# x seeded into PSUM by ScalarE and new layouts of the scratch tensors in a two-layer convolution kernel

**Trace summary.** One profiled execution on the slowest core, in us unless ns is written; L12 is line 12 of the kernel. 1 busy time (PEld: TensorE's weight loads), 2 busy tenths in 40 slices (PEclk: granted clock), 3 DMA queues, 4 the chain that ended last, 5 costly groups with the idle time before them and its releaser, 6 DMA issues.

```text
span 4841.9 us, 39775 instructions
## 1 busy us (share of the span) xinstructions
PE 3802.2 (79%) x12644; PEld 1643.9 (34%) x12644; DVE 3324.7 (69%) x4760; ACT 1750.5 (36%) x2430; POOL 400.0 (8%) x428
## 2 busy tenths in 40 slices
PE   3346649987889749987889848988798949997887
PEld 2004413322444313332444413333344413432222
DVE  2344439987767638987767746989677726897665
ACT  1453227775111027776111025778011104571000
POOL 0000000001211000000212000000211100002221
PEclk9668879998999879998999978999899979998888
DMA  5883378887989868878888867878888853357888
GB/s 170 320 321 115 90 247 275 267 284 274 334 319 339 304 222 298 281 275 279 325 316 320 335 210 277 288 251 313 296 319 329 328 181 108 111 203 280 334 340 334
DMA packets 361453, 1308.72 MB, mean 270 GB/s; under 512 B 36646, under 2 KB 71462, under 8 KB 295710
## 3 DMA queue, kind: packets, MB, share of 16 engines
q1 hardware_dynamic: 226078, 869.92, 52.4%
q10 hardware_dynamic: 135168, 436.26, 23.9%
HBM read 840.47 MB, written 465.58 MB: 270 GB/s over the span
## 4 chain that ended last, share of the span: by engine, by line
PE 51%; DMA 14%; DVE 10%; issue 8%; ACT 5%; ACTq 1%; POOL 1%; SPq 0%; DVEq 0%; POOLq 0%
PE bank L692 11%; PE bank L660 9%; PE bank L623 7%; DMA Y<-proj_d 5%; DMA Z<-gate_d 5%; PE bank L695 4%; PE bank L641 4%; PE bank L644 3%; DVE ring L1266 3%; PE bank L547 3%; PE bank L579 2%; PE bank L587 2%; PE bank L569 2%; DMA Z<-pool_d 2%; PE bank L560 2%
## 5 line engine op out<-in xcount | busy, mean ns | idle before, releaser
L692 PE MATMUL bank<-Z,wup 128*128 128x512 f32 x2048 | 998.8, 630 | 153.1 <-DVE ring L1266 63.4
L1266 DVE TENSOR_TENSOR ring<-ring,bank 128x1024 f32<-128x1024 f32 x512 | 601.6, 1216 | 402.7 <-PE bank L695 391.2
L623 PE MATMUL bank<-Z,wpool 128*128 128x512 f32 x1024 | 506.5, 618 | 155.0 <-issue 104.3
L692 PEld LDWEIGHTS bank<-Z,wup 128*128 128x128 f32 x2048 | 399.6, 201 | 648.2 <-issue 500.4
L714 ACT ACTIVATE Z<-ring 128x2048 bf16<-128x2048 f32 x256 | 487.8, 1905 | 208.7 <-ACT Z L721 79.2
L547 PE MATMUL bank<-ring,wproj 128*32 128x512 f32 x2048 | 307.2, 727 | 222.1 <-DMA ring<-in_x 162.8
L996 DVE TENSOR_TENSOR Z<-ring 128x1024 f32<-128x1024 f32 x256 | 312.3, 1220 | 241.8 <-DMA ring<-in_x 239.6
L660 PE MATMUL bank<-Y,taps 128*128 128x512 f32 x1040 | 473.4, 597 | 4.3 <-ACT Y L837 4.3
L918 POOL TENSOR_TENSOR Y<-Y,Z 128x512 f32<-128x512 f32 x128 | 162.1, 1266 | 3132.2 <-DMA Z<-gate_d 3132.2
L623 PEld LDWEIGHTS bank<-Z,wpool 128*128 128x128 f32 x1024 | 196.1, 196 | 459.2 <-issue 378.8
L641 PE MATMUL bank<-Y,wscan 128*128 128x512 f32 x512 | 306.9, 681 | 19.4 <-ACT Y L834 19.4
(11 more groups left out here) (163 smaller groups left out, 4429.8 us busy)
## 6 DMA issues: line engine op xcount, KB each, us to landing
ring<-in_x SPq DMA_DIRECT2D x512, 1024.0 KB, 8.7
out<-ring ACTq DMA_DIRECT2D x256, 1024.0 KB, 10.8
Z<-pool_d SPq DMA_DIRECT2D x256, 512.0 KB, 5.1
pool_d<-Z SPq DMA_DIRECT2D x128, 512.0 KB, 4.4
proj_d<-Z ACTq DMA_DIRECT2D x128, 256.0 KB
sum_d<-Z SPq DMA_DIRECT2D x128, 256.0 KB, 4.9
gate_d<-Z ACTq DMA_DIRECT2D x128, 256.0 KB, 4.7
Z<-sum_d ACTq DMA_DIRECT2D x128, 256.0 KB, 5.5
```

What stands on the lines that cost most here:

```text
L623: mm(dst, wpool[:, h, o * P:(o + 1) * P], pl[j % 2][:, h, :], start=h == 0, stop=False)
L692: mm(bank[:, 2 * pair[e] + m, :], wup[:, h * P:(h + 1) * P], up[p % 2][:, a:a + 512], start=True, stop=False)
L1266: tt(xv, xv, bank[:, 2 * pair:2 * pair + 2, :].rearrange("p k n -> p (k n)"), ALU.add).then_inc(s["added"], 1)
```

**Old kernel.**

| | us |
|---|---|
| median of 3 runs (4839.52 to 4848.91) | 4839.96 |
| the profiled execution's own time | 4843.75 |
| its span | 4841.9 |
| TensorE busy in the span | 3802.2 |
| VectorE busy | 3324.7 |
| ScalarE busy | 1750.5 |
| GpSimd busy | 400.0 |
| the additions of x on VectorE (L1266, 512 of them) | 601.6 |

**Reference program.**

```python
# layer 0
xp = jnp.einsum('bchw,mc->bmhw', x, w_in)                  # 256 -> 16 channels
fs = jnp.fft.fftshift(jnp.fft.fft2(xp, norm='ortho'), axes=(-2, -1))
enh = (jnp.abs(fs) + EPS) * gain[None] * jnp.exp(1j * jnp.angle(fs))
x_enh = jnp.fft.ifft2(jnp.fft.ifftshift(enh, axes=(-2, -1)), norm='ortho').real
x = x + jnp.einsum('bmhw,cm->bchw', x_enh, w_out)
# layer 1
y = (x - mu) * lax.rsqrt(var + EPS) * gn_w + gn_b          # mu, var over one image
y = y.reshape(B, C, h, 2, w, 2).mean(axis=(3, 5))
y = jnp.einsum('oc,bchw->bohw', w_in, y)
y, gate = y[:, :128], y[:, 128:]
y = silu(depthwise_conv3x3(y, w_dw))
y = 0.5 * (bidir_scan_of_rows(y) + bidir_scan_of_columns(y)) * sigmoid(gate)
y = jnp.einsum('oc,bchw->bohw', w_out, y)
out = x + jax.image.resize(y, (B, C, H, W), method='bilinear')
```

**Patch.**

- Setup's gain chunks are computed inside stage A, one before each of the first 17 projections (ScalarE's tanh likewise); their loads, the finishing on VectorE and the round trip of one row through DRAM are placed in A too, and the engines no longer wait for them before A.
- The 32 projected channels lie in DRAM as blocks of 32 x 4 x 32 x 512, in the order in which they are written. The enhanced images, the statistics loads, the stores of the split sums and the loads of the enhanced part go by access patterns in which the outermost dimension is larger, or the rows longer; one of the two statistics loads becomes two. Weights are permuted to match, and the Fourier matmuls read every second column of their stationary operand.
- In stage E ScalarE copies x into a pair of PSUM banks before the matmuls, which accumulate onto it; then ScalarE copies the pair back to the ring's slot. VectorE's addition is gone. A tile's store is issued after its two copies and after the first seed of the tile two further on.

```diff
-        proj_d = scratch("proj_d", [B, 2 * CM, PIX])
+        proj_d = scratch("proj_d", [B, 32, 4, 2 * CM, 512])
...
-            pairs = [(fwd[:, :, :], t["fwd"].rearrange("(t p) n -> p t n", p=P)),
+            pairs = [(fwd[:, :, :], t["fwd"].rearrange("(p t) n -> p t n", t=2)),
...
-            for n in range(NSLOT // 16):
+
+            def load_basis(n):
                 if n >= 2:
                     sp.wait_ge(s["gain_ps"], n - 1)
                 sp.dma_start(basis[n % 2], t["basis"][:, 16 * n:16 * n + 16, :]).then_inc(s[f"basis_in{n % 2}"], 16)
+            load_basis(0)
+            load_basis(1)
...
-                sp.dma_start(img[c % 4], proj_d[b, c, :].rearrange("(t p n) -> p t n", t=2, p=P)).then_inc(s[f"img_in{c % 4}"], 16)
+                sp.dma_start(img[c % 4], proj_d[b, :, :, c, :].rearrange("p k (t n) -> (p k) t n", t=2)).then_inc(s[f"img_in{c % 4}"], 16)
...
+                        if a % 2 and 2 <= a // 2 + 2 < GCHUNKS:
+                            load_basis(a // 2 + 2)
+                        if a == 2 * GCHUNKS + 5:
+                            move_rowb()
...
-                        for dst, src in ((xe_t[it % 2], xe_d[b]), (xq_t[it % 2], proj_d[b, CM:2 * CM])):
-                            sp.dma_start(dst, src.rearrange("m (g n) -> g m n", g=8)[:, :, it * 1024:(it + 1) * 1024])\
-                              .then_inc(s[f"st_in{it % 2}"], 16)
+                        sp.dma_start(xe_t[it % 2], xe_d[b].rearrange("m (g n) -> (m g) n", g=8)[:, it * 1024:(it + 1) * 1024])\
+                          .then_inc(s[f"st_in{it % 2}"], 16)
+                        second = proj_d[b, :, :, CM:2 * CM, :].rearrange("(g q) k m n -> q k m g n", q=4)[it // 2]
+                        for j in range(2):
+                            sp.dma_start(xq_t[it % 2][:, j * 512:(j + 1) * 512], second[2 * (it % 2) + j]).then_inc(s[f"st_in{it % 2}"], 16)
...
-                        sp.dma_start(ps_d[b, i].rearrange("m (g n) -> g m n", g=8), part[src]).then_inc(s["ps_out"], 16)
+                        sp.dma_start(ps_d[b, i].rearrange("m (g n) -> (m g) n", g=8), part[src]).then_inc(s["ps_out"], 16)
...
-                            last = mm(bank[:, 6, tx * SIDE:(tx + 1) * SIDE], img[c % 4][:, ty, tx * P:(tx + 1) * P], fwd[:, ty, :],
+                            last = mm(bank[:, 6, tx * SIDE:(tx + 1) * SIDE], img[c % 4][:, ty, tx::2], fwd[:, ty, :],
...
+                        if p < GCHUNKS:
+                            gain_chunk(p)
+                        if p == GCHUNKS:
+                            mix_weights()
                         project(b, p)
...
-                            if 2 * u + e >= 3:
-                                pe.wait_ge(s["added"], 2 * u + e - 2)
+                            pe.wait_ge(s["x_seeded"], 2 * u + e + 1)
                             for m in range(2):
                                 a = e * 1024 + m * 512
-                                mm(bank[:, 2 * pair[e] + m, :], wup[:, h * P:(h + 1) * P], up[p % 2][:, a:a + 512], start=True, stop=False)
+                                mm(bank[:, 2 * pair[e] + m, :], wup[:, h * P:(h + 1) * P], up[p % 2][:, a:a + 512], start=False, stop=False, skip_group_check=True)
                         for r in range(4):
                             g32 = slice(32 * r, 32 * r + 32)
                             last = mm(bank[:, 2 * pair[r // 2] + r % 2, :], wxe[g32, p % 2, h * P:(h + 1) * P], xe_c[p // 2 % 2][g32, :],
-                                      start=False, stop=True)
+                                      start=False, stop=True, skip_group_check=True)
...
-                act.dma_start(proj_d[b, :, p * 2048:(p + 1) * 2048].rearrange("m (k n) -> k m n", k=4), pstage[q]).then_inc(s[f"proj_out{q}"], 16)
+                act.dma_start(proj_d[b, p].rearrange("k m n -> (k m) n"), pstage[q]).then_inc(s[f"proj_out{q}"], 16)
...
-                    act.dma_start(xe_d[b, c, :].rearrange("(t p n) -> p t n", t=2, p=P),
+                    act.dma_start(xe_d[b, c, :].rearrange("(p t n) -> p t n", t=2, p=P),
...
+                        if a % 2 == 0 and a // 2 < GCHUNKS:
+                            tanh_chunk(a // 2)
...
-                        px = xe_d[b, :, g * 4096:(g + 1) * 4096].rearrange("m (j k n) -> k j m n", j=2, k=4)
+                        px = xe_d[b, :, g * 4096:(g + 1) * 4096].rearrange("m (j k n) -> k m j n", j=2, k=4)
...
+                    def pair_of(i, e):
+                        m = (2 * (64 * b + i) + e) % 3
+                        return bank[:, 2 * m:2 * m + 2, :].rearrange("p k n -> p (k n)")
+
+                    def seed_x(i, e):
+                        n = 2 * (64 * b + i) + e
+                        src = x_ready(act, "E", b, i)
+                        if n >= 3:
+                            act.wait_ge(s["added"], n - 2)
+                        A(pair_of(i, e), src[:, e * 1024:(e + 1) * 1024], ACT.Copy).then_inc(s["x_seeded"], 1)
+
+                    def evict(i, e):
+                        dst = x_ready(act, "E", b, i)
+                        act.wait_ge(s["up_ps"], 64 * b + i + 1)
+                        A(dst[:, e * 1024:(e + 1) * 1024], pair_of(i, e), ACT.Copy).then_inc(s["added"], 1)
+                    seed_x(0, 0)
+                    seed_x(0, 1)
+                    seed_x(1, 0)
                     for i in range(64):
                         p, h = divmod(i, 2)
                         if h == 0 and p % 2 == 0 and p // 2 + 1 < 16:
                             load_enhanced(p // 2 + 1)
                         if h == 0 and p + 4 < 32:
                             load_gating(p + 4)
-                        if i:
-                            store_out(b, i - 1)
                         if other is not None:
                             for n in pieces_of(i):
                                 after_piece(other, n)
-                    store_out(b, 63)
+                        evict(i, 0)
+                        if i + 1 < 64:
+                            seed_x(i + 1, 1)
+                        evict(i, 1)
+                        if i + 2 < 64:
+                            seed_x(i + 2, 0)
+                        store_out(b, i)
...
+            def finish_setup():
+                dve.wait_ge(s["te_setup"], 1)
...
+                        if a == 2 * GCHUNKS + 8:
+                            finish_setup()
...
-                        xs = x_ready(dve, "E", b, i)
-                        dve.wait_ge(s["up_ps"], u + 1)
-                        for e in range(2):
-                            pair, xv = (2 * u + e) % 3, xs[:, e * 1024:(e + 1) * 1024]
-                            tt(xv, xv, bank[:, 2 * pair:2 * pair + 2, :].rearrange("p k n -> p (k n)"), ALU.add).then_inc(s["added"], 1)
...
-    block = (_np.arange(P)[:, None] // CM == _np.arange(P)[None, :] // CM).astype(_np.float32)
+    block = (_np.arange(P)[:, None] % 8 == _np.arange(P)[None, :] % 8).astype(_np.float32)
...
-        "wtile": _np.tile(w_out0, (1, 8)),
-        "wrep": _np.tile(w_out0.T, (8, 1)),
+        "wtile": _np.repeat(w_out0, 8, axis=1),
+        "wtile6": _np.tile(w_out0, (1, 6)),
+        "wrep": _np.tile(_np.repeat(w_out0.T, 2, axis=0), (4, 1)),
```

More of the change, by code:

```diff
@@ L117, in columns @@
     for j in range(2):
-        c[:, 16 + j] = part % 2 == j
+        c[:, 16 + j] = np.arange(P) % 2 == j
     c[:, 18] = 0.5
@@ L134 @@
 SLOTS = 6
+GCHUNKS = NSLOT // 16
 ROWSTEPS, STEPS = 36, 71
@@ L242, in build @@
         extra = yv(7200, 256).rearrange("p (m k) -> p m k", m=CM)
+        wt6 = yv(7456, 192).rearrange("p (t n) -> p t n", t=2)
         rawpool = yv(3328, 512).rearrange("p (t n) -> p t n", t=2)
@@ L294, in of_lines @@
             return a.rearrange("p (r w) -> p w r", w=4) if col else rows4(a)
-        names = """consts_in basis_in0 basis_in1 gain_ps gain_t rowb_out rowb_in ve_setup te_setup mv_setup phase
+        names = """consts_in basis_in0 basis_in1 gain_ps gain_t rowb_out rowb_in ve_setup te_setup phase
         x_in0 x_in1 x_in2 x_in3 x_in4 x_in5 x_out0 x_out1 x_out2 x_out3 x_out4 x_out5
@@ L303, in build @@
         z_ps v_ps tanh_done gates_done take_done scans_done merged sum_out0 sum_out1 gtanh_done g_st gate_out0 gate_out1
-        rg_in0 rg_in1 pl_gate y_fin xe_in0 xe_in1 up_rows up_ready up_ps added"""
+        rg_in0 rg_in1 pl_gate y_fin xe_in0 xe_in1 up_rows up_ready up_ps x_seeded added"""
         s = {n: ctx.enter_context(nc.semaphore(n)) for n in names.split()}
@@ L353, in _ @@
                      (yv(256, 256), t["wrep"]), (yv(512, 128), t["block"]), (yv(640, 128), t["ident"]),
-                     (yv(768, 16)[0:GK, :], t["wgain"])]
+                     (yv(768, 16)[0:GK, :], t["wgain"]), (wt6, t["wtile6"].rearrange("(t p) n -> p t n", p=P))]
             for dst, src in pairs:
                 sp.dma_start(dst, src).then_inc(s["consts_in"], 16)
-            for n in range(NSLOT // 16):
+            def load_basis(n):
                 if n >= 2:
@@ L384, in _, with move_rowb @@
```

(66 more changed lines are left out.)

**Effect.** The kernel now needs 5.8% less time.

The changed kernel took 4561.99 us (median of 4 runs, 4560.38 to 4566.87) against 4839.74 us before: the ratio is 0.9425, with a 95% interval of 0.9409 to 0.9441, and 278 us are gained. The profiled execution has a span of 4558.6 us, against 4841.9.

What follows compares the result with a forecast made beforehand. The prediction took each of four successive stages to be bounded differently, largely by waits for transfers, with TensorE busy most of the output stage. It summed 4840 - 75 - 144 - 40 = 4581 us and predicted 4580, range 4490 to 4680.

Steps and rivals of the forecast that it cites:

- Setup and A: Setup and stage A: gain building inside A, at 320 to 345 GB/s, ends near 315 us instead of 395; 75 us off.
- Statistics parts: Statistics part of each of the four D stages: transfers reaching 323 GB/s instead of 206; 36 us per image, 144 off.
- waits for the stores of the split sums: Stage D: matmuls wait 28 us for split sums to be stored and read back; 14 us per image off.
- the loops: Statistics loops of stage D, waiting for the two loads and also held by round trips; 22 us per image off.
- Stage E: Output stage, addition moved to ScalarE: 8 us off each of the first three and 16 off the last, 40 in all.
- it fits, mostly behind the Fourier matmuls: Stage E: ScalarE's four copies of 1024 columns cost about 3.9 us per half step of 7 to 7.7 us.
- the prediction's strongest case for a slower kernel: Stage E: ScalarE's in-order waits stop TensorE; 1.1 us per half step loses 280 us, about 4900 us; slower 0.06.
- frees little: Stage E with a next image in work: TensorE is busy 432 of 492 us, so moving the addition gains little.
- Ring and stores: Stage E: x needed a step earlier and the store leaving after the next seed eat the ring's slack; no separate size.

**Why the prediction was right, and where its steps missed.**

The prediction was 4580 us, within 4490 to 4680; the measured time is 4562. The main cause is that some transfers had run on few of the 16 DMA engines, and others had waited behind them, while now they run on all: their outermost dimensions were 8, 4 or 2, and with 8 the trace shows a share of 0.51 for loads that run alone, as much as eight of the 16 engines can give. With every new layout and setup inside A, but the addition left on VectorE, the kernel takes 4483 us, 357 us less than before, and putting single access patterns back costs 116 us (statistics loads and split stores), 84 us (the projections' store, with its old place in DRAM, measured with setup ahead of A) and 64 us (the enhanced part's loads). The new access patterns of the Fourier stage's image loads and stores were not put back; the first stage B, which has them and no other stage beside it, changed by 2 us. The other half of the change, x seeded into PSUM by ScalarE, costs 79 us, and 278 us remain.

**Setup and A, forecast 75 us off, measured 78.** The size was right, and the reason covers only a part. The step said that hiding setup inside A gives it. With setup ahead of A again the kernel took 4572.7 us, 11 us more and hardly clear of noise, and A by itself fell to 232 us with 402 GB/s in its middle, from 292 us with 318. With the projections' store put back on an outermost dimension of 4 as well, A took 296 us again, with 318 GB/s in its middle. So about 64 us come from that store, and the overlap on top of it moves the end of A by 17 us in the traces. What the overlap would give with the old store was not run. The step may have held for that kernel; then the two gains stand in for one another, and that the forecast met the measurement is partly luck. The step took 320 to 345 GB/s as what A can move. With setup in it the new A moves 339, but without the basis loads it moves 402, and the step had no term for the store; a share of 0.86 for 318 GB/s, with TensorE and VectorE waiting for x, was the sign that some DMA engines were idle while others were behind.

**Statistics parts, forecast 144 us off, measured 168.** The direction and the mechanism were right: these loads are what TensorE and VectorE waited for, and where they run alone they went from 135 GB/s on half of the engines to 302 on all. The waits for the stores of the split sums fell from 28.2, 28.2, 27.5 and 20.4 us to 15.2, 14.6, 16.2 and 13.5, which is 45 us or 11 per image against the 14 forecast. The rest, 168 - 45 = 123 us, is 31 per image for the loops against 22 forecast: they are the mis-sized term. With both patterns put back the statistics parts lost 125 of the 168 us; the remaining 43 have no cause shown. Some 12 of them are in the waits for the split sums, which came back to 92 us in sum and not to 104. The other 31 us are in the loops; where the statistics loads ran alone on half of the engines, they moved 168 GB/s with the patterns put back and 135 before the change.

**Stage E, the four output stages of 64 tiles, forecast 40 us off, measured 29.** This is a sum of two things that the prediction did not see apart. The layouts alone took 101 us off (from 502, 509, 503 and 456 us to 491, 494, 495 and 389), 67 of them in the last E, where the transfers had been held at 330 GB/s by small loads with an outermost dimension of 2; the forecast had 40 for everything. And seeding put 72 us back. The step "it fits, mostly behind the Fourier matmuls" failed: it compared ScalarE's busy time, 3.9 us (measured 4.1), with the half step, the time of one tile, but what counts is the loop between the two engines. In the last E a copy out, the seed into the pair that it freed and the matmuls onto this seed follow one another every 5.38 us, and TensorE has 0.41 us of idle time in that. ScalarE has some 2.2 us in each loop to issue transfers. A store and two loads fit in; four more loads, 2.4 to 4.2 us of issuing every fourth half step, do not, and where they took 3.9 us TensorE stood still for 3.8 us. That was the mechanism of the prediction's strongest case for a slower kernel, though the issues that it listed were those of the stores; it asked for 1.1 us per half step and got 0.3 (79 us over 256 half steps). With these issues on SyncE the seeded kernel takes 4368 us, against 4454 with the additions on VectorE and the same issues: seeding was sound, and its place behind the issues was not. These two runs also answer the step that moving the addition "frees little" while a next image is in work: the first three stages E take 478, 481 and 489 us with the additions on VectorE and 455, 450 and 456 us with seeding, and the last, which waits for transfers, takes 388 and 390. The page "DMA: Bandwidth & Descriptors" of the Trainium skill says, under "Issuing engines are not separate DMA queues", that starting transfers on several engines saves only the time to initiate them, which is usually small beside the transfer. The measurement differs where the issuing engine is in the chain: the move was worth 194 us of 4562.

**Ring and stores.** The prediction feared that x needed a step earlier and the later store would eat the slack of six slots. No run shows it: the seeded kernel with the loads issued by SyncE has the same ring and order of stores, and its last E takes 390 us at a share of 0.96, against 388 us with the additions on VectorE.

**What to carry to other kernels.**

Look at the DMA share and the rate together, in a stretch where every engine waits for a transfer: a share that stays at 0.87 there, or at 0.51 with one load alone, meant here that some of the DMA engines had nothing to do, and a store of a tenth of the bytes was the one that held the rest. Count the outermost dimension of both access patterns, also of small transfers. Before work is moved to an engine that looks idle, list what else stands in its order, waits and DMA issues included: if it then stands in a loop with the bounding engine, the room in that loop, here some 2.2 us in 5.38, is all that hides them. And where two parts of a change act on one stage, try each without the other: here one near-zero sum hid a gain of 101 us and a loss of 72.

**What the runs showed of the hardware.**

- Stores of 7.9 MB in all among 86 MB, with an outermost dimension of 4, lowered the rate of all from 402 to 318 GB/s. Loads of 4 MB among some 150 with one of 2 lowered it from 351 to 321.
- With all transfers spread, a share of 1.02 meant 402 GB/s in A and 354 GB/s where loads of the gain basis were mixed in: a full share is not one rate. Nor is a half one: at 0.51 the statistics loads moved 135 GB/s in the kernel before and 168 GB/s with the new layouts and the old outermost dimension.
- Issuing four loads of 64 KB held ScalarE for 2.4 to 4.2 us in the last E, 0.63 us for one in the median; the issue of a 1 MB store took 0.34 us.
- The issue of one store of projections (256 KB) took ScalarE 0.52 us with an outermost dimension of 4 and 0.33 us with the new pattern.
